# Gathering 280 source-row tiles during the counting stage and refilling the ring from an ordered copy

### What does this kernel compute?

```python
hx = (x @ Wg).reshape(n, h, f)
...
al = jnp.exp(al - m[dst])
al = al / jax.ops.segment_sum(al, dst, num_segments=n)[dst]
out = jax.ops.segment_sum(hx[src] * al[:, :, None], dst, num_segments=n)
return out.reshape(n, h * f) + b
```

```python
row, col, norm = _gcn_norm(edge_index, n)
```

### What was edited?

A new class gathers the last 280 tiles, pair by pair, through 8 slots of SBUF while the counting runs, and SyncE stores each pair to a DRAM buffer `hx_staged` in edge order. In the first layer's aggregation GpSimd no longer gathers; SyncE loads a quad of 532 KB from `hx_staged` into the ring once its slot is free, with up to 4 loads in flight. The first projection is moved ahead of the counting, since the gathers need its rows. The stores of the counts go from SyncE to ScalarE's queue. The second layer is as before.

```diff
+class Staging:
+    FIRST = RING // 2
+    SLOTS = 8
...
+    def on_gpsimd(self, pool):
+        for n in range(PAIRS - self.FIRST):
+            i = n % self.SLOTS
+            if n >= self.SLOTS:
+                pool.wait_ge(self.left[i], after(16 * (n // self.SLOTS)))
+            for k in range(2):
+                t = 2 * (self.FIRST + n) + k
+                pool.indirect_dma_start(
+                    out=self.rows[:, 2 * i + k, :], out_offset=None, in_=self.g.hx_rows,
+                    in_offset=bass.IndirectOffsetOnAxis(ap=self.g.src_i[:, t:t + 1], axis=0)
+                ).then_inc(self.came[i], 16)
+    def on_sync(self, sp):
+        for n in range(PAIRS - self.FIRST):
+            i = n % self.SLOTS
+            sp.wait_ge(self.came[i], 32 * (n // self.SLOTS + 1))
+            sp.dma_start(self.g.hx_staged[2 * n * P:(2 * n + 2) * P, :].rearrange("(k p) r -> p k r", p=P),
+                         self.rows[:, 2 * i:2 * i + 2, :]).then_inc(self.left[i], 16)
...
 class Gather:
+    LAG = 4
...
+    def staged_on_sync(self, sp):
+        def landed(q):
+            n = q - HELD
+            sp.wait_ge(self.back[n % self.LAG], after(16 * (n // self.LAG + 1)))
+            sp.sem_inc(self.in_order, 1)
+        self.on_sync(sp, 2 * HELD)
+        for q in range(HELD, QUADS):
+            sp.wait_ge(self.freed, after(q - HELD + 1))
+            n, slot = q - HELD, 4 * (q % HELD)
+            sp.dma_start(self.ring[:, slot:slot + 4, :],
+                         self.g.hx_staged[4 * n * P:4 * (n + 1) * P, :].rearrange("(k p) r -> p k r", p=P)
+                         ).then_inc(self.back[n % self.LAG], 16)
+            if n >= self.LAG - 1:
+                landed(q - self.LAG + 1)
+        for q in range(QUADS - self.LAG + 1, QUADS):
+            landed(q)
...
@@ counts @@
+        staging = Staging(nc, ctx, g)
             def _(sp):
-                for w in windows:
-                    c.store(sp, w)
-                c.all_stored(sp, c.MAIN)
+                staging.on_sync(sp)
...
+                staging.on_gpsimd(pool)
...
-                c.on_scalar(act, windows, whole, False)
+                c.on_scalar(act, windows, whole)
+                c.all_stored(act, c.MAIN)
...
@@ aggregate @@
-                g.gather.on_gpsimd(pool, PAIRS)
+                if layer:
+                    g.gather.on_gpsimd(pool, PAIRS)
...
-                g.gather.on_sync(sp)
+                if layer:
+                    g.gather.on_sync(sp)
+                else:
+                    g.gather.staged_on_sync(sp)
...
@@ main_program @@
+                project_nodes(nc, g, io, 0, io["x"], True)
                 g.counter = Counter(nc, graph, g)
                 counts(nc, g, io)
-                project_nodes(nc, g, io, 0, io["x"], True)
```

More of the change, by code:

```diff
@@ L630, in edge_terms, with __init__ @@
     return {"load": load, "store": store, "vector": on_vector, "scalar": on_scalar, "tensor": on_tensor, "rounds": ROUNDS}
+class Staging:
+    FIRST = RING // 2
+    SLOTS = 8
+    def __init__(self, nc, ctx, g):
+        s = Space(nc, ctx, "stg")
+        self.g, self.rows = g, s.sb("rows", [P, 2 * self.SLOTS, ROW])
+        self.came = [s.pool_sem(f"came{k}") for k in range(self.SLOTS)]
+        self.left = [s.sem(f"left{k}") for k in range(self.SLOTS)]
+        s.arm()
+    def on_gpsimd(self, pool):
[15 more added lines that the diff above has]
+                         self.rows[:, 2 * i:2 * i + 2, :]).then_inc(self.left[i], 16)
+        for i in range(self.SLOTS):
+            sp.wait_ge(self.left[i], after(16 * len(range(i, PAIRS - self.FIRST, self.SLOTS))))
 class Gather:
     AHEAD = ((56, 56, 56, 56), (34, 42, 46, 56))
+    LAG = 4
     def __init__(self, nc, ctx, g, layer):
@@ L645, in __init__ @@
         self.in_order, self.freed = s.sem("in_order"), s.sem("freed")
+        self.back = [s.sem(f"back{k}") for k in range(self.LAG)]
         s.arm()
@@ L660, in on_gpsimd, with on_sync @@
         self.sent = upto
-    def on_sync(self, sp):
-        for q in range(PAIRS):
+    def on_sync(self, sp, upto=PAIRS):
+        for q in range(upto):
             sp.wait_ge(self.came[q % FLIGHT], 32 * (q // FLIGHT + 1))
@@ L859, in on_vector, with on_scalar @@
             first = last
-    def on_scalar(self, act, windows, whole, stores):
+    def on_scalar(self, act, windows, whole):
         def visit(p, w):
@@ L878, in evict @@
                            ACT.Copy).then_inc(self.read[i], 1)
-            if stores:
-                self.store(act, w)
+            self.store(act, w)
         first = self.bound(act, windows[0])
@@ L1152, in _ @@
             def _(act):
-                counter.on_scalar(act, before_nodes, whole, True)
+                counter.on_scalar(act, before_nodes, whole)
                 act.wait_ge(weighed, after(1))
                 act.activation(g.w_self[:, :, 0:H], self_v[:, :, :], ACT.Exp).then_inc(exp_done, 1)
-                counter.on_scalar(act, before_fill, whole, True)
+                counter.on_scalar(act, before_fill, whole)
                 act.wait_ge(weighed, after(2))
@@ L2399, in main_program @@
         g.count_rows = dram("count_rows", [2 * NP, HALF], F16)
+        g.hx_staged = dram("hx_staged", [(ET - RING) * P, ROW])
         constants(nc, g)
```

### Where does the old version spend its time?

The page is one execution under the profiler, slowest core; times in us unless marked ns, Lnnn a source line. Parts: engine busy times, 40 slices in busy tenths (PEclk is TensorE's granted clock), DMA queues, the critical chain, the costliest instruction groups (busy, mean ns, idle before and its releaser), DMA issues. The chain is left out here.

```text
span 4498.1 us, 62644 instructions
## 1 busy us (share of the span) xinstructions
PE 2881.1 (64%) x16001; PEld 1845.2 (41%) x16126; DVE 2078.5 (46%) x4809; ACT 655.6 (15%) x1418; POOL 993.2 (22%) x988
## 2 busy tenths in 40 slices
PE   5588513444546743345555736941999999999576
PEld 2244313322424533113333535730656565655345
DVE  6577524845535734433223430036544444444463
ACT  6355200022000000120000011213000000000131
POOL 0000072041777533435555101020000000000000
PEclk9899856666868965566777858975999999999697
DMA  3111342101333243113333253223121212131101
GB/s 121 31 44 41 104 141 82 44 31 64 108 103 108 81 144 119 57 61 105 102 103 104 68 220 113 103 88 126 56 97 62 100 54 100 57 101 56 35 0 40
DMA packets 206568, 379.38 MB, mean 84 GB/s; under 512 B 35807, under 2 KB 155344, under 8 KB 203222
## 3 DMA queue, kind: packets, MB, share of 16 engines
q1 hardware_dynamic: 117786, 181.72, 11.8%
q0 software_dynamic: 50384, 139.33, 11.0%
q10 hardware_dynamic: 38272, 56.91, 3.6%
HBM read 270.37 MB, written 108.29 MB: 84 GB/s over the span
## 5 line engine op out<-in xcount | busy, mean ns | idle before, releaser
L1982 PE MATMUL hop_wide<-hop_hs,counts 128*128 128x512 bf16 x3000 | 983.2, 380 | 0.0
L1984 PE MATMUL hop_narrow<-hop_hs,counts 128*128 128x256 bf16 x3125 | 852.8, 273 | 168.3 <-DMA hop_hs<-hop_parts 162.1
L656 POOL DMA_INDIRECT gat_ring<-hx_rows,src_i x784 | 797.2, 1017 | 526.3 <-issue 226.4
L1982 PEld LDWEIGHTS hop_wide<-hop_hs,counts 128*128 (+1 forms) x3125 | 305.1, 98 | 533.0 <-issue 164.3
L1363 PE MATMUL agg_acc<-gat_ring,agg_oh 128*128 x976 | 313.0, 470 | 218.9 <-DVE agg_oh L1294 162.1
L1363 PE MATMUL agg_acc<-agg_msg,agg_oh 128*128 x976 | 273.3, 428 | 179.3 <-issue 97.0
L781 PE MATMUL look_bank<-look_pieces,look_part 128*128 128x125 bf16 (+1 forms) x2352 | 172.8, 236 | 297.0 <-issue 207.5
L1363 PEld LDWEIGHTS agg_acc<-gat_ring,agg_oh 128*128 128x128 f32 x976 | 206.4, 229 | 324.9 <-issue 296.0
L847 DVE TENSOR_SCALAR cnt_oh<-cnt_number,cnt_column 128x1600 f16 x490 | 295.3, 632 | 80.9 <-DMA grf_edge<-in_edge_attr 41.9
L1984 PEld LDWEIGHTS hop_narrow<-hop_hs,counts 128*128 (+1 forms) x3125 | 306.0, 98 | 35.3
L1294 DVE TENSOR_SCALAR agg_oh<-nodes,dst_f,w_cols 128x128 f32<-128x128 f32 x488 | 149.7, 356 | 361.4 <-DMA x_mid<-agg_y 211.6
(11 more groups left out here) (409 smaller groups left out, 3524.4 us busy)
## 6 DMA issues: line engine op xcount, KB each, us to landing
look_part<-src_low SPq DMA_DIRECT2D x28, 896.0 KB
hop_hs<-hop_parts POOLq DMA_DIRECT2D x25, 960.0 KB
hop_parts<-hop_parts SPq DMA_DIRECT2D x125, 192.0 KB, 1.9
counts<-count_rows ACTq DMA_DIRECT2D x5, 4000.0 KB, 32.4
exp_w<-in_L_ffn_w SPq DMA_DIRECT2D x16, 1024.0 KB, 6.7
hop_acc<-x_gcn SPq DMA_DIRECT2D x125, 128.0 KB
x_gcn<-hop_acc SPq DMA_DIRECT2D x125, 128.0 KB, 1.8
count_rows<-cnt_out SPq DMA_DIRECT2D x34, 400.0 KB
```

What stands on the lines that cost most here:

```text
L656: pool.indirect_dma_start(out=self.ring[:, t % RING, :], out_offset=None, in_=self.g.hx_rows, in_offset=bass.IndirectOffsetOnAxis(ap=self. ...
L1982: pe.matmul(wide[bank][:, :], count, hs[:, t, 0:2 * D], start=(t == 0), stop=(t == NB - 1), skip_group_check=True)
L1984: return pe.matmul(narrow[bank], count, hs[:, t, 2 * D:3 * D], start=(t == 0), stop=(t == NB - 1), skip_group_check=True)
```

### How long did it take before?

| what | number |
|---|---|
| median of 3 runs | 4,499.27 us |
| profiled execution, its span | 4,499.87 us, 4,498.1 us |
| busy: TensorE, VectorE, ScalarE, GpSimd | 2,881.1, 2,078.5, 655.6, 993.2 us |
| mean granted TensorE clock | 0.814 of full speed |
| counting | GpSimd's iota at 153.64 us to the last eviction, which ends at 491.38 us |
| first projection | first load issued at 496.72 us; the lookup's first work at 570.82 us |
| ring filled by GpSimd | 573.79 to 715.5 us, 112 gathers |
| first aggregation | about 1,100 to 1,578 us |

### What happened to the run time?

The kernel now needs 4.6% more time.

The kernel became slower: 4,708.99 us (median of 10 runs) against 4,504.68 us, a ratio of 1.0455 with a 95% interval of 1.042 to 1.049.

| stage | before | after | difference |
|---|---|---|---|
| counting, GpSimd's iota to the end of the last eviction | 153.6 to 491.4 us: 337.7 | 228.9 to 917.8 us: 688.9 | +351.2 |
| first aggregation, first to last `msg` on VectorE | 1,103.0 to 1,572.4 us: 469.4 | 1,454.2 to 1,781.1 us: 326.9 | -142.5 |
| mean granted clock | 0.814 | 0.794 | |

The account below looks back on a forecast made before the run. The prediction took VectorE to pace the first aggregation, waiting for tiles GpSimd was still gathering. Its sum was 4,499 - 128 (aggregation) + 25 (counting) = 4,396 us, given as 4,400 us, range 4,350 to 4,490.

Parts of the forecast that it names:

- The counting's cost, 25 us: Counting, 338 us with GpSimd idle: 280 gathers at 0.95 + 0.30 us take 350 us, so it ends 15 to 35 us later.
- The question asked of the trace: Counting: VectorE's wide f16 tensor_scalar does not seem to hold a gather up; the tensor_tensor does (1.40 us), but is absent there.
- The aggregation's gain, 128 us: First aggregation: without VectorE's waits for tiles GpSimd is still gathering, the stage gives back 120 to 140 us.
- 2.8 us a visit: First aggregation: VectorE's pace once the last gather is issued; 122 visits take about 340 us instead of 478.
- The rival that was named: Counting: gathers, stores and one-hots obstruct each other, 1.78 + 0.30 us a gather, stage grows by 245 us; slower had chance 0.11.

### Why was the prediction wrong?

The prediction was 4,400 us: 128 us saved in the aggregation, 25 us lost in the counting. Measured: 142.5 saved, 351.2 lost, 4,709 us.

**The main cause.** While GpSimd issues indirect gathers back to back, one in 1.25 us, TensorE's releases reach the engines that wait for them some 42 us late (in the trace's record of semaphore updates 42.5 us after four matmuls had ended, and 0.02 us in the kernel before), and a loop that goes round through TensorE crawls. In the counting 10 to 32 matmuls ran in 50 us instead of 248, for as long as the 280 gathers lasted. With the gathers alone beside the counting, and no stores, that stage took 686.0 us instead of 337.7; with gathers of 32 bytes a row 685.7; with the same number of bytes loaded and stored by SyncE 343.2; and with the change in full but a gather every 2.1 us 365.0.

**The counting's cost, 25 us: the step that failed.** It was priced as the gathers' own length (280 at 1.25 us, about 350 us, beside 338 us of counting), as if the two ran side by side untouched. The gathers did take 368 us (279.0 busy and 88.9 of issue). But in those 368 us hardly any counting was done, and nearly all of it came afterwards: the two stages ran one behind the other, 351 us longer.

**The question asked of the trace was turned the wrong way round.** The prediction asked whether VectorE delays a gather, found that its f16 tensor_scalar does not, and took that for peace. That much held: the staged gathers have a median of 946 ns. Whether a gather delays another engine wasn't asked. The trace of before answers it, in a stage that gathers and then goes on without gathers (stretches of the lookup: busy us of TensorE, weight loads, VectorE, ScalarE and GpSimd with instruction counts, granted clock, DMA share, GB/s):

```profile
572.00:720.00 148.00, 22.43 (x156) 12.96 (x156) 21.09 (x31) 0.00 (x0) 109.54 (x113) 0.52 0.45 132
720.00:875.00 155.00, 93.79 (x1020) 78.48 (x1020) 130.95 (x199) 0.00 (x0) 0.00 (x0) 0.73 0.15 54
```

156 matmuls in 148 us beside 112 gathers, 1,020 in the next 155 us. The timeline of the same stage shows the beat, one matmul every 2.80 us:

```profile
629.72 0.27 PE L781 MATMUL look_bank<-look_pieces,look_part 128*128 128x125 bf16 x1 [2.54 <-issue]
...
631.12 0.10 PEld L781 LDWEIGHTS look_bank<-look_pieces,look_part 128*128 128x128 f16 x1 [2.70 <-issue]
...
632.52 0.27 PE L781 MATMUL look_bank<-look_pieces,look_part 128*128 128x125 bf16 x1 [2.54 <-issue]
...
633.92 0.10 PEld L781 LDWEIGHTS look_bank<-look_pieces,look_part 128*128 128x128 f16 x1 [2.70 <-issue]
...
635.32 0.27 PE L781 MATMUL look_bank<-look_pieces,look_part 128*128 128x125 bf16 x1 [2.53 <-issue]
```

A weight load stands midway between two matmuls, so TensorE takes one instruction in 1.40 us here, with no wait shown before any of them. The crawling counting has the same pace from visit to visit, although its four matmuls still run in a row: a visit has 8 matmuls and 8 weight loads, 16 times 1.40 is 22.4 us, and the one-hot tiles come every 22.4 to 22.5 us (median), with the stores, without them and with rows of 32 bytes. So the hold-up goes by TensorE's instructions, and it meets straight-line code as well as loops.

**The aggregation's gain, 128 us: right in size, for a wrong reason.** The prediction put VectorE's long waits there, 121.7 us in all, down to tiles still being gathered. But they stand before the one-hot tiles, and the wait for a quad stands in the code before `msg`, VectorE's weighting of a quad of gathered tiles, one instruction earlier; that group of the kernel before sat idle for little, none of it for a tile:

```profile
L1280 DVE TENSOR_TENSOR agg_msg<-gat_ring,w_cols x121 | 150.4, 1243 | 40.4 <-issue 24.0 <-DVE agg_res L1310 14.4
```

The one-hot tiles wait for TensorE's release. So these 121.7 us were the same effect: TensorE held up by the gathers. The stage before shows it by the gathers' density (two stretches of 40 us, columns as above):

```profile
1280.00:1320.00 40.00, 9.18 (x20) 5.80 (x20) 5.17 (x9) 0.42 (x1) 30.55 (x32) 0.50 0.40 107
1460.00:1500.00 40.00, 31.80 (x132) 23.22 (x132) 31.81 (x56) 4.45 (x15) 32.51 (x25) 1.00 0.39 110
```

Beside 32 gathers, one in 1.25 us, 20 matmuls ran; beside 25, one in 1.6 us on average, 132. Taking GpSimd's gathers out of the stage took the waits away (23.8 us are left), and the refill by SyncE, at a DMA share of 0.65, cost nothing that shows. Both readings take the same waits away, so that the size came out was luck. The prediction's 2.8 us a visit came from 1,500 to 1,580 us, taken as free of gathers, though 22 of them still ran there; without gathers the stage took 326.9 us for 122 visits, 2.68 us each. Read rightly, the rows told of a cost that goes where dense gathers go.

**The rival that was named** let the kernel end at 4,615 us because the gathers themselves would stretch to 2.08 us each. They kept 1.25 us. Gathers that did come every 2.1 us, with a fill between them, were the cure for the counting and not the harm.

**The clock** followed and didn't lead: it was granted at 0.50 while TensorE stood mostly idle in the counting, and at 1.00 in the same loop after the gathers ended.

### What carries over to other kernels?

Before moving GpSimd's gathers beside other work, compare in the trace how fast TensorE goes with and without gathers in one stage, and don't take an idle GpSimd and free DMA engines for a free slot. A wait is named by the code that stands at it: look which semaphore that instruction waits for, above all where the releaser shown is a DMA that ended long ago. Dense gathers belong beside work that doesn't use TensorE, or have to be spread out; bytes moved by SyncE cost the counting loop almost nothing.

### What did the runs show of the hardware that was not expected?

- A 128-row indirect DMA of GpSimd every 1.25 us slows a loop through TensorE about fourteenfold (36 matmuls in 100 us instead of 502), with 32 bytes a row as with 1,040; one every 2.1 us doesn't, and in the aggregation one in 1.6 us didn't. The Trainium skill, page "SBUF — State Buffer", section "Who interferes with whom", says that "PE and ACT never wait on anyone" and that DMA never contends with a compute engine. As to the DMA traffic these runs agree (485 matmuls in 100 us at 341 GB/s); the first sentence is about ports of SBUF, and no run shows whether this delay is one of a port, but as a rule for what may overlap it doesn't hold here.
- The delay builds up and drains: the counting started normally beside the gathers, crawled from about 250 us on, and stayed slow for some 26 us after the last gather.
- A GpSimd fill of 128x512 words lengthens VectorE's 1,600-wide f16 tensor_scalar from 632 to 1,019 ns. The same section of the Trainium skill gives a rule for such pairs, a port pair that VectorE's fast modes and GpSimd hold against each other. The trace agrees in that both suffer: the fill took 852 ns beside the counting and 539 ns after it.
- VectorE's 1,040-wide f32 tensor_tensor holds a gather up: 111 gathers of the first aggregation started inside one, with a median of 1,354 ns instead of 946, nearly all ending 0.8 to 0.9 us after it. That spreads the gathers from 1,460 to 1,500 us to one in 1.6 us: 32.5 us busy and 25 times 0.30 us of issue make up the 40 us.

What stays open: by which path the gathers reach TensorE. GpSimd's issuing isn't told apart from the handling of the 128 rows that each gather puts into its queue, since the short ones have 128 rows too. Nor is it known whether the matmuls end late or only their signals arrive late (their ends are modelled in the trace). The pace is one of every TensorE instruction, weight loads included, and every execution here was recorded by the profiler, so a part of its own recording in the delay can't be ruled out. Where between 1.25 and 1.6 us the crawl sets in wasn't measured.
